# Graph attention with masks turned on TensorE: column groups of 32 in all matmuls, eleven pairs instead of fourteen, and 0.8w by DMA

### What does this kernel compute?

```
Wh, We = x @ W, ent @ W                      # x: 8192x64, ent: 8192x64
w, v   = Wh @ a1, We @ a2
scores = w[:, None] + v[None, :]             # 8192 x 8192
e      = where(scores > 0, scores, 0.2 * scores)
e      = where(adj > 0, e, NEG_BIG)          # adj: int32, 8192 x 8192
h      = softmax(e, axis=1) @ ent + x
out    = layernorm(x + elu(h))
```

### What was edited?

Fourteen pairs become eleven, so a strip has 42 singles instead of 36. The matmuls of the masks and of the products with `ent` are cut into groups of 32 columns: twice as many instructions, each with half the columns of weights. 0.8w is computed once for all strips, turned by one matmul, stored to a tensor in HBM, and read back for each strip by a DMA that repeats it on all partitions; the diagonal, the matmul and the copy of each strip go. The points in a strip at which the parts of the division and the norm are placed move by one to four tiles.

```diff
-    PAIRS = 14
+    PAIRS = 11
...
-        W8_AT, WIDE_AT = 30, 36
-        DIVIDE_AT, MEAN_AT, VARIANCE_AT = 20, 38, 48
-        EXP_AT = 27
-        H_AT, SUM_AT, CENTRE_AT, NORM_AT = 22, 30, 43, 53
+        DIVIDE_AT, MEAN_AT, VARIANCE_AT = 24, 42, 51
+        EXP_AT = 31
+        H_AT, SUM_AT, CENTRE_AT, NORM_AT = 26, 34, 46, 54
...
+            def load_w8(s):
+
+                rows = w8_kept_rows[s * NB:(s + 1) * NB, :].rearrange("(o b) p -> o (b p)", o=1)
+                sp.dma_start(w8_bcast[:, s % TURN, :], rows.broadcast_to([P, SB])).then_inc(w8_ready[s % TURN], 16)
+
+            sp.wait_ge(w8_rows_ready, 2)
+            sp.dma_start(w8_kept_rows, w8_rows[:, :]).then_inc(w8_kept, 16)
+            sp.wait_ge(w8_kept, 16)
+            for s in range(TURN):
+                load_w8(s)
+
             for s in range(NS):
+                if TURN <= s + 2 < NS:
+                    sp.wait_ge(exp_done, s * NT)
+                    load_w8(s + 2)
...
-            def copy_w8(s):
-                act.wait_ge(w8_ps_ready, s + 1)
-                nc.scalar.activation(w8_bcast[:, s % TURN, :], misc_ps[:, :], ACT.Copy).then_inc(w8_ready, 1)
...
+                if n == 0:
+                    act.wait_ge(w8_ready[s % TURN], (s // TURN + 1) * 16)
...
-            w8_of(0)
+            nc.vector.tensor_scalar(w8_col[:, :], w_col[:, :], 1.0 - ALPHA, None, ALU.mult).then_inc(w8_rows_ready, 1)
...
+                    dve.wait_ge(w8_turned, 1)
+                    nc.vector.tensor_copy(w8_rows[:, :], epi_ps[0:N // P, 0, :]).then_inc(w8_rows_ready, 1)
...
+            pe.wait_ge(w8_rows_ready, 1)
+            pe.wait_ge(v_min_step, 2)
+            nc.tensor.matmul(epi_ps[0:N // P, 0, :], w8_col[:, :], ident_f[:, :], start=True, stop=True)\
+                .then_inc(w8_turned, 1)
...
-                        for g in range(P // F):
-                            at = t % CT * P + g * F
-                            mm = nc.tensor.matmul(bank[g * F:(g + 1) * F, b * P:(b + 1) * P],
-                                                  marks[slot(s, t // CT)][:, b, at:at + F],
+                        for g in range(P // G):
+                            at = t % CT * P + g * G
+                            mm = nc.tensor.matmul(bank[g * G:(g + 1) * G, b * P:(b + 1) * P],
+                                                  marks[slot(s, t // CT)][:, b, at:at + G],
...
-                    mm = nc.tensor.matmul(h_ps[i * F:(i + 1) * F, :], ent_sb[:, t, :], probs[:, t % RING, :],
-                                          start=(pair == 0), stop=(pair == NH - 1), skip_group_check=True)
+                    for g in range(F // G):
+                        mm = nc.tensor.matmul(h_ps[i * F + g * G:i * F + (g + 1) * G, :],
+                                              ent_sb[:, t, g * G:(g + 1) * G], probs[:, t % RING, :],
+                                              start=(pair == 0), stop=(pair == NH - 1), skip_group_check=True)
...
-            def guard_w8(s):
-                pe.wait_ge(w8_diag_ready, s + 1)
-                if s > 1:
-                    pe.wait_ge(epi_step, (s - 2) * NEPI + 4)
-                nc.tensor.matmul(misc_ps[:, :], ones_f[:, :], w8_diag[:, :], start=True, stop=True)\
-                    .then_inc(w8_ps_ready, 1)
```

More of the change, by code:

```diff
@@ L116, in gat_resnorm_kernel @@
         w8_bcast = sb("w8_bcast", [P, TURN, SB], fp32)
-        w8_diag = sb("w8_diag", [P, SB], fp32)
+        w8_col = sb("w8_col", [P, N // P], fp32)
+        w8_rows = sb("w8_rows", [N // P, P], fp32)
         shift_diag = sb("shift_diag", [P, TURN, NB, P], bf16)
@@ L139, in gat_resnorm_kernel @@
         mean_ent = sb("mean_ent", [P, 1, F], fp32)
-        w_cur = sb("w_cur", [P, NB], fp32)
-        w8_cur = sb("w8_cur", [P, NB, 1], fp32)
         e_cur = sb("e_cur", [P, NB, 1], fp32)
@@ L191, in gat_resnorm_kernel @@
         maxed = sem("maxed")
[L192 to L195, removed]
+        w8_turned = sem("w8_turned")
+        w8_rows_ready = sem("w8_rows_ready")
+        w8_kept = sem("w8_kept")
+        w8_ready = [sem(f"w8_ready{i}") for i in range(TURN)]
         guard_step = sem("guard_step")
@@ L236, in cleaned_before @@
             return n - sum(q < n for q in BY_ACT)
+        w8_kept_rows = nc.dram_tensor("w8_kept_rows", [N // P, P], fp32).ap()
         block = ctx.enter_context(nc.Block())
@@ L295, in diagonal @@
                                           .broadcast_to([P, NB, P]), col.broadcast_to([P, NB, P]), ALU.mult)
[L297 to L303, removed]
             def diag_shift(s):
@@ L367, in period @@
                             load_columns(*divmod(chunk, NC), i % LH)
-                    if t == W8_AT and s + 1 < NS:
-                        diag_w8(s + 1)
                     if t == GUARD_AT and s + 1 < NS:
                         diag_shift(s + 1)
-            diag_w8(0)
             pool.wait_ge(pro_pe, 3)
@@ L458, in period @@
                             exp_of_h(s - 1)
-                    if s + 1 < NS and t <= WIDE_AT + 3 < e:
-                        copy_w8(s + 1)
             for m in range(NT // NB):
@@ L465, in _ @@
                     .then_inc(v_bcast_ready, 1)
-            copy_w8(0)
             for q in BY_ACT:
@@ L469, in _ @@
             act.wait_ge(banks_flagged, 1)
-            act.wait_ge(w8_ready, 1)
             for u in range(AHEAD):
@@ L555, in row_max @@
                                                accum_out=vmax_part[:, s % TURN, b, c:c + 1]).then_inc(maxed, 1)
[L557 to L561, removed]
             def guard(s):
-                n = s * NGUARD
+                n, w_now = s * NGUARD, w_col[:, s * NB:(s + 1) * NB]
                 dve.wait_ge(maxed, (s + 1) * NQ)
@@ L570, in guard @@
                 chained(nc.vector.scalar_tensor_tensor(out=g_a[:, :], in0=g_b[:, :], scalar=v_min[:, 0:1],
-                                                       in1=w_cur[:, :], op0=ALU.max, op1=ALU.add), guard_step, n + 3)
+                                                       in1=w_now, op0=ALU.max, op1=ALU.add), guard_step, n + 3)
                 chained(nc.vector.scalar_tensor_tensor(out=g_b[:, :], in0=g_a[:, :], scalar=ALPHA, in1=g_a[:, :],
                                                        op0=ALU.mult, op1=ALU.max), guard_step, n + 4)
-                chained(nc.vector.scalar_tensor_tensor(out=g_a[:, :], in0=w_cur[:, :], scalar=ALPHA, in1=g_b[:, :],
+                chained(nc.vector.scalar_tensor_tensor(out=g_a[:, :], in0=w_now, scalar=ALPHA, in1=g_b[:, :],
                                                        op0=ALU.mult, op1=ALU.subtract), guard_step, n + 5)
@@ L623, in period @@
                     if t == 0:
-                        dve.wait_ge(w8_ready, s + 1)
+                        dve.wait_ge(w8_ready[s % TURN], (s // TURN + 1) * 16)
                     for u in range(NU):
@@ L640, in period @@
                             variance(s - 1)
-                    if s + 1 < NS and t == W8_AT:
-                        w8_of(s + 1)
                     if s + 1 < NS and t == GUARD_AT:
@@ L774, in turn @@
                     pe.wait_ge(h_copied, s + 1)
-                    pe.wait_ge(w8_ready, s + 1)
+                    if s:
+                        pe.wait_ge(epi_step, (s - 1) * NEPI + 4)
                 nc.tensor.matmul(epi_ps[:, b, 0:F], hsum[:, b * P:(b + 1) * P], fold[:, :], start=True, stop=True)
@@ L791, in period @@
                         turn(s - 1, u - TURN_FROM)
-                    if s + 1 < NS and t <= WIDE_AT < e:
-                        guard_w8(s + 1)
-            guard_w8(0)
             for u in range(AHEAD):
```

### What does the profiler show before the change?

One profiled execution on the slowest core, in us unless ns is written; L12 is line 12 of the kernel. 1 busy time (PEld: TensorE's weight loads), 2 busy tenths in 40 slices (PEclk: granted clock), 3 DMA queues, 4 the chain that ended last, 5 costly groups with the idle time before them and its releaser, 6 DMA issues.

```text
span 1291.9 us, 29926 instructions
## 1 busy us (share of the span) xinstructions
PE 1087.3 (84%) x12677; PEld 435.5 (34%) x12677; DVE 1141.7 (88%) x1494; ACT 986.7 (76%) x1485; POOL 351.9 (27%) x349
## 2 busy tenths in 40 slices
PE   5049898889989888998988899898889989888995
PEld 3023333333333333333333333333334333333332
DVE  7999989899899999999999999999899999999331
ACT  2648877778887777888777788878778877777893
POOL 3011133241423224142322414242241424223022
PEclk9559999999999999999999999999999999999997
DMA  9987657576675867667586766758676674772000
GB/s 216 196 142 129 112 89 136 99 133 103 108 128 96 135 101 131 109 108 127 91 136 108 126 115 103 130 85 139 108 123 117 105 128 82 136 118 51 2 6 5
DMA packets 76614, 142.44 MB, mean 110 GB/s; under 512 B 10816, under 2 KB 12864, under 8 KB 76352
## 3 DMA queue, kind: packets, MB, share of 16 engines
q0 software_dynamic: 65536, 134.23, 62.2%
q1 hardware_dynamic: 10944, 6.31, 1.9%
HBM read 272.65 MB, written 2.10 MB: 213 GB/s over the span
## 4 chain that ended last, share of the span: by engine, by line
PE 58%; DVE 17%; issue 12%; ACT 10%; DMA 1%; SPq 1%; POOL 1%; ACTq 0%; POOLq 0%; DVEq 0%
PE h_ps L742 26%; PE den_ps L749 15%; PE single_ps L731 8%; DVE junk L552 6%; DVE pair_ps L618 6%; PE pair_ps L731 5%; ACT single_ps L420 5%; ACT probs L436 4%; DVE marks L538 3%; PE epi_ps L776 2%; PE epi_ps L768 1%; DMA x_all<-in_x_dram 1%; PE epi_ps L777 1%; ACT den_sb L406 1%; ACT probs L442 1%
## 5 line engine op out<-in xcount | busy, mean ns | idle before, releaser
L552 DVE CUSTOM_DVE_ANT_0 junk<-v_bcast,marks 128x2048 bf16<-128x2048 bf16 x256 | 590.4, 2308 | 2.1
L742 PE MATMUL h_ps<-probs,ent_sb 128*64 128x512 f32 x2048 | 534.2, 605 | 0.0
L442 ACT ACTIVATE probs<-single_ps,v2k_col 128x512 f32<-128x512 f32 x576 | 384.7, 686 | 130.1 <-PE single_ps L731 129.3
L618 DVE TENSOR_SCALAR pair_ps<-w_bcast,nv_col,vk_col 128x512 f32<-128x512 f32 x448 | 341.4, 807 | 82.4 <-ACT probs L436 80.4
L420 ACT ACTIVATE single_ps<-w_bcast,v_col 128x512 f32<-128x512 f32 x576 | 399.0, 693 | 0.0
L436 ACT ACTIVATE probs<-pair_ps 128x1024 f32<-128x1024 f32 x224 | 229.5, 1025 | 98.6 <-issue 81.8
L749 PE MATMUL den_ps<-probs,ones_f 128*32 128x512 f32 x2048 | 283.2, 626 | 0.0
L731 PE MATMUL single_ps<-shift_diag,marks 128*64 128x128 bf16 x4608 | 214.5, 226 | 57.9 <-ACT single_ps L420 57.9
L265 POOL DMA_DIRECT2D marks<-in_adj_dram x120 | 99.9, 833 | 592.4 <-PE single_ps L731 436.0
L731 PEld LDWEIGHTS single_ps<-shift_diag,marks 128*64 128x64 bf16 x4608 | 161.0, 112 | 272.7 <-issue 160.2
L731 PE MATMUL pair_ps<-shift_diag,marks 128*64 128x128 bf16 x3584 | 152.5, 223 | 116.8 <-DVE pair_ps L618 116.6
(11 more groups left out here) (89 smaller groups left out, 425.8 us busy)
## 6 DMA issues: line engine op xcount, KB each, us to landing
marks<-in_adj_dram POOLq DMA_DIRECT2D x128, 1024.0 KB, 9.3
ent_sb<-n_L_gnn_entity_embs_dram SPq DMA_DIRECT2D x4, 512.0 KB, 6.8
x_all<-in_x_dram SPq DMA_DIRECT2D x1, 2048.0 KB, 11.2
out_dram<-y_b SPq DMA_DIRECT2D x16, 128.0 KB, 6.1
marks<-in_L_gnn_a_dram SPq DMA_DIRECT2D x2, 0.2 KB, 2.3
marks<-in_L_gnn_W_dram SPq DMA_DIRECT2D x1, 16.0 KB, 1.9
```

Of the source, the lines that this page charges most:

```text
L442: nc.scalar.activation(probs[:, t % RING, :], single_ps[nth_single(k) % BANKS][:, :], ACT.Exp, bias=v2k_col[:, t:t + 1]).then_inc(exp_done, 1)
L552: nc.vector.tensor_tensor_reduce(out=junk[:, q % 2, :], in0=v_bcast[:, c * QC:(c + 1) * QC], in1=marks[slot(s, c)][:, b, :], scale=1.0, sc ...
L618: nc.vector.tensor_scalar(pair_ps[:, i, :], w8_bcast[:, s % TURN, :], nv8_col[:, t + i:t + i + 1], vk_col[:, t + i:t + i + 1], ALU.max, AL ...
L742: mm = nc.tensor.matmul(h_ps[i * F:(i + 1) * F, :], ent_sb[:, t, :], probs[:, t % RING, :], start=(pair == 0), stop=(pair == NH - 1), skip ...
```

### How fast was the old version?

| | before |
|---|---|
| median of 3 runs | 1294.74 us (1293.42 to 1295.88) |
| the profiled execution | 1293.77 us, span 1291.9 us |
| TensorE (PE) busy, whole span | 1087.3 us, 84% |
| VectorE (DVE) busy, whole span | 1141.7 us, 88% |
| ScalarE (ACT) busy, whole span | 986.7 us, 76% |
| GpSimd (POOL) busy, whole span | 351.9 us, 27% |
| from 170 to 1230 us (1060 us) | PE 943.85, DVE 968.95, ACT 839.83 us busy, granted clock 0.98 |
| exp of a pair (L436) | 224 of 1025 ns |
| matmul for 0.8w (L768) | two records of a 128x512 matmul per strip, 1.12 us for both where one was read |
| idle of VectorE before a pair (L618) | 82.4 us, 80.4 of them for the exp of L436 |
| idle of ScalarE before a single's exp (L442) | 130.1 us, 129.3 of them for the mask of L731 |

### Faster or slower?

Change in run time: -6.1%.

| | before | after |
|---|---|---|
| median | 1294.08 us (4 runs, 1293.31 to 1295.88) | 1215.08 us (4 runs, 1209.74 to 1222.98) |
| ratio | | 0.9393, 95% interval 0.9337 to 0.9448 |
| profiled span | 1291.9 us | 1211.0 us |

A forecast was written before the change was run, and what follows sets the result against it. VectorE (91% busy) and TensorE (89%) were nearly full, the followed waits running through TensorE. The fullest engine losing about 4 us in each of 16 strips, 64 us, gave 1,231 us, range 1,205 to 1,280.

The forecast's parts named there:

- Borders between 64 and 32 columns: On TensorE: each width change costs about 0.13 us, two for four tiles; with 32 columns throughout 67 us vanish.
- Twice as many matmuls can start in time: On TensorE: mask matmuls of 128 columns can start every 14 ns instead of 28, so streaming time stays the same.
- The rival: On TensorE: starts no closer than 28 ns, masks 13.7 us a strip longer, kernel near 1,355 us; slower given 0.17.
- The fullest engine sets the strip: Three pairs fewer: VectorE 4.8 us less a strip, ScalarE 4.6 us more; the fullest engine's loss is the gain.
- The matmul for 0.8w: On TensorE, once a strip: its removal saves about 1.1 us a strip.
- The strip's length: A strip of 64 tiles takes about 71 us, 1,140 us for 16 strips.
- The 4 us: Per strip, the fullest engine's busy time falls by about 4 us; by 16 strips, 64 us.

### Why the sum came out near, and which of its steps failed

The forecast was 1,231 us (1,205 to 1,280); measured were 1215.08 us. The time lies in the range, but half of the gain came from a part of the change to which the forecast gave nothing.

The main cause of the 79 us is twofold. Moving the division and norm of the last strip one to four tiles later, done alone in the kernel before, gave 1255.2 us, 39 us less. The groups of 32 columns gave most of the rest: with the places moved, 0.8w by DMA and fourteen pairs kept, they took the time from 1256.1 to 1221.5 us, 34.6 us. Eleven pairs then added 6.5 us (1221.5 to 1215.1), which the runs hardly resolve. The shares depend on the order: with eleven pairs the columns are worth 21.7 us, and with the DMA in place the later places are worth 26.3 us. What the places are worth with 32 columns was not measured.

- **Borders between 64 and 32 columns.** Forecast: they cost about 0.13 us each, two for four tiles, and vanish, 67 us of TensorE's work. The mechanism held: row sums went from 1.00 to 0.86 us and the mask behind them from 0.57 us (16 matmuls for two tiles, with a border) to 0.22 us for the 16 matmuls of one tile without one. With the products alone put back to 64 columns each took 1.01 us in place of 0.86, and the kernel 1251.5 us, more than with masks and products both in 64 (1236.8 us). The sum over the run was too high: by the columns alone TensorE's busy time fell by 44.5 us with fourteen pairs (1067.1 to 1022.6) and by 47.0 us with eleven (1067.0 to 1020.0), by estimate 0.09 us for each of the 512 borders. The Trainium skill states, in "TensorEngine Tiling (Array Packing)", section Key Properties, that a change of tiling mode drains TensorE. The trace agrees as far as each border adds 0.12 to 0.15 us; no run shows by itself that a drain is what takes them.
- **Twice as many matmuls can start in time.** Forecast from the row sums, of which four had started within about 20 ns. This held: 16 mask matmuls in 0.22 us, 14 ns apart, where they had been 28 ns apart, so masks of a tile took no longer than before. The rival, in which 28 ns was the least distance, would have cost about 60 us and did not occur. The Trainium skill, "TensorE: Matmul & The Clock Gate", section "Wait — 56ns, not 53.3ns?", has a start-to-start floor of about 25 ns however few columns a matmul streams; across column groups this trace goes below it, and the trace decides.
- **The fullest engine sets the strip.** Forecast: three pairs fewer take 77 us from VectorE and give ScalarE 74 us, the fullest engine loses 4 us a strip, and that is the gain. Busy time moved by a little less: VectorE's fell by 69.9 us, ScalarE's rose by 60.9 us. What it was worth was mis-sized. With 64 columns the three pairs brought 19.3 us, with 32 only 6.5 us, as most of what VectorE no longer worked it waited: with 64 columns 65.5 us less work and 53.1 us more before the exp of a pair, with 32 columns 56.6 us less and 46.6 us more (48.9 to 95.5). These waits are alike in both, so they do not tell why the pairs are worth more with 64 columns; that stays open. And the columns, which take no pair from VectorE, shortened the kernel by 34.6 us: in the two profiled executions, 29.2 us apart, VectorE waits 17.8 us less for the exp of a pair (66.7 to 48.9) and works 10.2 us less (1138.6 to 1128.4). The strip followed the waits between the engines and not the work of the fullest one alone.
- **The matmul for 0.8w.** Counted as 1.1 us of TensorE a strip, in a sum that VectorE and not TensorE decided. It has that size: beside the later division TensorE's busy time fell from 1084.5 to 1067.1 us by it. In the time the DMA is worth 11.7 us when it is the only part of the change (1282.4 us), beside the later division nothing that can be resolved.
- **The step that was missing.** The places moved as part of the change, and the forecast gave them no term. The waits of before held it: VectorE stood 39.8 us in front of the first instruction of the division, in all 16 strips, 12.7 us of it in the last strip, where it is not to be had. The other 27.1 us are 1.7 to 1.8 us in each of 14 strips and 3.4 us in one, on the engine that was 91% busy in the middle of the run. With the places alone moved these waits are gone, and those before pairs fell by 10.6 us (80.4 to 69.8); that a late division delayed the next pair, and so the exp that VectorE then waited for, is the likely reason of the second part and was not shown by itself.
- **The strip's length** was taken as about 71 us, from a first strip that begins at 80 us and a last one that ends near 1230 us. The last one ends near 1275 us, where its h is copied, and the division recurs every 75 us before. From 170 to 1150 us VectorE is idle 65.7 us, about 5 us of such a strip, 1.7 of them in front of the division (22.0 us in all) and 2.7 before pairs (35.6 us). The 4 us do not rest on this length, as they are counts of instructions times their duration.

So the forecast's 4 us a strip were not the mechanism: 16 times 4 us is 64 us and lies near 79 us by luck, because a gain that was not counted made up for pairs and borders that were counted too high.

### What carries over to other kernels?

Read the fullest engine's waits one by one, short ones too: a wait of 1.8 us that recurs in every strip, for a result that another engine is about to give, was removed here by placing the instruction four tiles later, at no cost in work. Keep TensorE's column groups of one width where pieces alternate every microsecond; narrowing only some of them can be worse than none. Where two engines feed one another and both are nearly full, count work moved between them at a fraction: here some four fifths of it came back as waits of the one for the other.

### What did the runs show of the hardware that was not expected?

Matmuls of 128 bf16 columns on different groups of 32 columns of TensorE follow one another every 14 ns, each with its own load of weights, and each load's record lasts 97 ns. A change between 64 and 32 columns costs 0.12 to 0.15 us where pieces follow one another without a pause, in either direction. In the kernel with products alone in 64 columns the granted clock was 1.00 from 170 to 1150 us, the upper of the two levels (2.4 GHz) to rounding, against 0.98 in the kernel before and in the changed kernel. TensorE was busy 94% of that stretch there and 89% in the other two. So it is not the clock that made this kernel 36 us slower than the changed one.
